# Column-grouped attention values, an expert bias added by VectorE, and fewer waits on TensorE in an attention and mixture-of-experts kernel

## The chip, the cores and the metric

The kernel runs as one program on one core of one Trainium2 chip. The metric is the device time of that core in microseconds (us), the median over several runs. The engines are TensorE (PE in the profile, its weight loads PEld), VectorE (DVE), ScalarE (ACT), GpSimd (POOL) and SyncE (SP, which here only starts DMAs).

## The reference

The input `x` has 16 batches of 128 rows and 256 features, the context `ctx` has the same shape, and all is f32.

1. Cross attention: `q` from the layer-normed `x`, `k` and `v` from `ctx`, 16 heads of width 16, two masks, softmax over 128 keys, `out = prob @ v`, added to `x`.
2. Feed-forward, on the layer-normed result: a shared GEGLU expert (256 to 2x512 to 256) for every row, and 12 routed GEGLU experts (256 to 2x768 to 256), of which each row takes its best two: `yE = act @ We2 + be2`, weighted by the softmax of the two router logits. Both are added to `x`.

## The kernel before

**Number format.** Each large product is made of three f32r products of high and low halves: ScalarE copies a result into a `..h` tile (the high half), VectorE subtracts to get the `..l` tile (the low half). The product of probabilities and values is a plain f32 product.

**Order.** The order on each engine is written out by hand, with semaphores between engines. Three stages follow one another:

- *Attention*, eight pairs of batches. In `pair`, TensorE does for pair p the end of batch `prev` = 2p-1 and the whole of `cur` = 2p: it transposes four heads of probabilities at a time (`prob_transposes`, L594, into `ps_t`), ScalarE copies them to `probT` (`prob_copy`, L985), and `values` (L605) multiplies them with the values of the head. Between these pieces it does the projections of the next pair (`put("k")`, `"q"`, `"v"`, `"xT"`, L519 and L531), the router of an earlier pair (`"r"`, `"l"`) and the scores (`scores`, L577 and L583). The scores use four groups of 32 rows of the array at once. Pairs 0 to 6 split `values` into four pieces with other work between them; in pair 7 and after it (`last_pair` and the code behind it) a whole batch of 16 heads is done in one piece, for three batches. `norm` (L1332, L1334) on VectorE reads `ps_o`, divides by the denominator, which is column 17 of a head's result, and frees `ps_o` for the next batch.
- *Router end and first half of the shared expert* (`chunk_ups`, `chunk_down`, with the tables that say which expert each slot of 128 rows belongs to).
- *Slots*, 43 of them, each 128 rows of one expert. TensorE's order in `tile(s)`: for each of three pieces, two transposes of the hidden rows of slot s-1 (`hid_transposes`, L806) and six products of 512 columns for slot s (`up`, L796); then two transposes of the input of slot s+1 (`x_slot`, L817); then the down product of slot s-1 (`down`, L829 and L830, six steps of a 512-column and a 256-column product), which ends with a product that adds the expert's bias `be2` (L831): its weights `sel_down` pick a row of `bias_tab`, and ScalarE makes `sel_down` for each slot (`pick_down`, L1129). The loop on TensorE holds ten slots per turn.

**Around the down product.** Its result lies in two halves of `ps_o`. Before: ScalarE copies the right half to `y_lo` (`y_low`, L1124), then VectorE adds the left half (`y_copy`, L1642) and signals `y_done`. VectorE's order in `tile(s)`, two slots per turn of its loop: read the ring place of slot s from a table in SBUF into a register (`value_load`, L1645), `hid_lo(s-1, 0)` (L1628), `add_bias(s, 0)` (L1619), `hid_lo(s-1, 1)`, `gate(s, 0)` (L1624), `add_bias(s, 1)`, `hid_lo(s-1, 2)`, `gate(s, 1)`, `add_bias(s, 2)`, `x_lo(s+1)` (L1633), `gate(s, 2)`, `y_copy(s-1)`. `down(s-1)` waits for all three `hid_lo(s-1, i)`.

The last part does the second half of the shared expert, gathers the slot results and stores.

Of the kernel before, what the change touches and what calls it, by code (L numbers as in the profile page):

```python
# [17 lines left out]
P = 128  # L18
B, S, D = 16, 128, 256
# [3 lines left out]
E = 12  # L23
# [11 lines left out]
VW, OW = HD + 1, 2 * HD  # L35
# [3 lines left out]
C_ID, C_UP = 0, P  # L39
C_EVEN = 2 * P  # L40
# [7 lines left out]
C_ALL = C_REGION + E  # L48
REGION = N
# [3 lines left out]
def build(nc, x_d, ctx_d, pad_d, sub_d, wq_d, wk_d, wv_d, bias_d, bst_d, tab_d, ws1_d, ws2_d, w1_d,  # L53
# [31 lines left out]
    ident_b = put("ident_b", [P, P], bf16)  # L85
    upper_b = put("upper_b", [P, P], bf16)
    ones_b = put("ones_b", [P, P], bf16)
    sel_v = put("sel_v", [P, P], f32r)
    sel_s = put("sel_s", [P, P], f32r)
    sel_down = put("sel_down", [P, P], f32r)  # L90
    wr = put("wr", [P, KC, E], f32)
    br = put("br", [P, E], f32)
    logits = put("logits", [P, TILES, E], f32)
# [22 lines left out]
    sel_ind = put("sel_ind", [P, SLOTS], f32)  # L116
# [42 lines left out]
    prob = [put(f"prob{i}", [P, 2, 4, P], f32, low) for i in range(2)]  # L159
    assert low[0] <= ring_at + 2 * SLOT_W * 4, low[0] - ring_at - 2 * SLOT_W * 4  # L160

# [8 lines left out]
    assert wk1[0] <= offset_of["hTh0"]  # L170

# [15 lines left out]
    up_bias = put("up_bias", [P, RING, 2 * HR], f32, ub)  # L187
# [20 lines left out]
    rt = [offset_of["up_bias"] + 2 * HR * 4]  # L208
    lg = put("lg", [P, TILES, E], f32, rt)
# [5 lines left out]
    ones_e = put("ones_e", [P, E], f32, rt)  # L215
    be = [offset_of["slot_r"]]
    base_e = put("base_e", [P, E], f32, be)
    assert rt[0] <= offset_of["mask_b"]
# [4 lines left out]
    assert rt[0] <= offset_of["up_bias"] + 2 * 2 * HR * 4  # L223
# [17 lines left out]
    def sem(name):  # L241
# [14 lines left out]
        "scores_ready", "shifted", "maxed", "exp_done", "pt_ready", "pt_copied", "pv_done", "normed"))  # L256
    added, idents_ready, setup_ready = sem("added"), sem("idents_ready"), sem("setup_ready")
    router_in = sem("router_in")
# [24 lines left out]
    y_ready, y_done, shared_bias_in, sel_down_ready = map(sem, (  # L283
        "y_ready", "y_done", "shared_bias_in", "sel_down_ready"))
# [21 lines left out]
    MASK_A, MASK_B = 2, 4  # L306
# [73 lines left out]
    with block:  # L380
# [3 lines left out]
        def _(sp):  # L384
            def load_ctx(pp):
# [7 lines left out]
            sp.dma_start(const[:, P:], const_d[:, P:]).then_inc(const_in, 16)  # L393
# [11 lines left out]
                         x_d[6 * P:, :].rearrange("(t p) d -> p t d", p=P)).then_inc(x_rest_in, 16)  # L405
            sp.dma_start(wr[:, :, :], wr_d.rearrange("(c p) n -> p c n", p=P)).then_inc(router_in, 16)
# [85 lines left out]
        def _(pe):  # L492
# [104 lines left out]
            def values(b, par, batch, groups=(0, 1, 2, 3)):  # L597

                for g in groups:
                    pe.wait_ge(pt_copied, batch * 4 + g + 1)  # L600
                    if g == 0 and not (isinstance(batch, int) and batch == 0):
                        pe.wait_ge(normed, batch)
                    for j in range(4):
                        h = 4 * g + j
# [40 lines left out]
            def last_pair(p, par):  # L645
# [9 lines left out]
                prob_transposes(b0, 0, 0, 1)  # L655
                scores(p, par, 1)
# [6 lines left out]
                prob_transposes(b0 + 1, 0, 0, 1)  # L663

            def pair(p, par, first, last):
# [33 lines left out]
                else:  # L699
                    prev = p * 2 - 1  # L700
                    put("r")
                    prob_transposes(prev, 0)
# [12 lines left out]
                    scores(p, par, 1)  # L715

# [68 lines left out]
            def up(s, i, place):  # L785

                if i == 0:
                    pe.wait_ge(xt_lo, s + 1)
                if isinstance(s, int) and s == 0:
                    pe.wait_ge(hidden, chunk(FRONT_G, 0) - 1)  # L790
                else:
                    pe.wait_ge(hid_done[i], s)
# [1293 lines left out]
```

## Time and profile before

| what | us |
|---|---|
| median of 3 runs (lowest to highest) | 623.46 (621.89 to 626.64) |
| the profiled execution, its own time | 626.71 |
| its span in the profile | 624.9 |
| PE busy | 593.1 |
| DVE busy | 441.2 |
| ACT busy | 274.5 |
| POOL busy | 365.5 |

The profile is of one execution, which was 3.25 us above the median of the runs; its span is 1.8 us shorter than its own time. Busy time is the time in which an engine had at least one instruction at work. Matmuls overlap one another in the records, so the chain of waits, not the mean duration, tells what one of them costs.

### The profile page before, as it was taken

The page shows a single profiled execution, that of the slowest core. Times are in us where ns is not written, and L with a number is a line of the kernel's source. Part 1 is how long each engine was busy: PE and PEld are TensorE (multiplying, and loading weights), DVE is VectorE, ACT ScalarE, POOL GpSimd, SP SyncE. Part 2 cuts the span into 40 slices and gives each one's busy share as a digit, 9 for nine tenths or more (in the row PEclk, how much of TensorE's full clock was granted, in tenths as well). Part 3 has the DMA queues.
Part 4 walks back from the last instruction along what each step waited for, and adds up shares of the span by engine and source line. Part 5 has one row for each costly group of instructions (what it writes and reads, how often), then busy time and mean ns, then how long its engine had stood idle before and what let it go on. Part 6 is the DMA issues. An engine that isn't in the chain of part 4 may idle for free.

```text
span 624.9 us, 13943 instructions
## 1 busy us (share of the span) xinstructions
PE 593.1 (95%) x4034; PEld 515.2 (82%) x4035; DVE 441.2 (71%) x975; ACT 274.5 (44%) x613; POOL 365.5 (58%) x419
## 2 busy tenths in 40 slices
PE   6899999999999987999999999999999999999995
PEld 5798988899879885778878888788887888889994
DVE  4788877877975765766666677677766667765777
ACT  3454555555453323444444444444444444444431
POOL 4254444430197685999874893978983982001773
PEclk8999999999886886999999999999999999999998
DMA  8952465657515233454653545446445331100443
GB/s 291 388 204 106 149 254 185 248 222 263 218 44 186 96 132 119 137 195 167 236 167 103 182 150 159 154 144 220 149 139 180 91 128 42 38 23 27 135 144 118
DMA packets 47619, 98.91 MB, mean 158 GB/s; under 512 B 4448, under 2 KB 23520, under 8 KB 47584
## 3 DMA queue, kind: packets, MB, share of 16 engines
q0 software_dynamic: 10976, 47.72, 23.2%
q1 hardware_dynamic: 36192, 50.41, 22.8%
q8 instruction: 21, 0.34, 0.2%
q10 hardware_dynamic: 416, 0.33, 0.2%
q14 instruction: 14, 0.11, 0.1%
HBM read 57.15 MB, written 39.19 MB: 154 GB/s over the span
## 4 chain that ended last, share of the span: by engine, by line
PE 86%; DVE 8%; issue 2%; ACT 2%; DMA 1%; POOL 0%; SPq 0%; ACTq 0%; DVEq 0%; POOLq 0%
PE ps_s L796 30%; PE ps_o L829 10%; PE ps_o L605 8%; PE ps_s L758 6%; PE ps_o L830 5%; PE ps_t L594 4%; PE ps_t L806 3%; PE ps_s L577 2%; PE ps_s L583 2%; PE ps_t L531 2%; PE ps_t L519 2%; PE ps_x L519 2%; PE ps_s L806 2%; PE ps_x L817 1%; DVE prob L1318 1%
## 5 line engine op out<-in xcount | busy, mean ns | idle before, releaser
L796 PE MATMUL ps_s<-ring,xTh 128*128 (+1 forms) x516 | 153.2, 419 | 0.5 <-DVE xTl L1633 0.5
L796 PEld LDWEIGHTS ps_s<-ring,xTh 128*128 128x128 f32 x516 | 89.1, 190 | 14.4 <-DVE xTl L1633 0.8
L1619 DVE TENSOR_TENSOR ag<-ps_s,up_bias 128x512 f32<-128x512 f32 x129 | 89.0, 690 | 12.5 <-PE ps_s L796 7.9
L829 PE MATMUL ps_o<-ring,hTh 128*128 x258 | 95.9, 409 | 0.8 <-issue 0.8
L1809 POOL TENSOR_TENSOR ring<-stage,ring 128x512 fp32r<-128x512 f32 x76 | 95.4, 1291 | 1.1
L796 PE MATMUL ps_s<-ring,xTl 128*128 (+1 forms) x258 | 80.9, 395 | 0.0
L830 PE MATMUL ps_o<-ring,hTl 128*128 x258 | 72.2, 280 | 0.0
L2025 POOL DMA_INDIRECT gath<-rows_out,idx_out x32 | 31.7, 990 | 65.9 <-DMA rows_out<-y_row 56.5
L1624 DVE TENSOR_TENSOR ag<-ag,ps_s 128x256 f32<-128x256 f32 x129 | 54.2, 420 | 16.1 <-ACT ps_s L1101 0.5
L1101 ACT ACTIVATE ps_s<-ag 128x256 f32<-128x256 f32 x129 | 50.2, 389 | 31.9 <-DVE ag L1619 30.5
L605 PEld LDWEIGHTS ps_o<-v_sb,probT 128*128 128x128 f32 x512 | 62.4, 194 | 0.1
L605 PE MATMUL ps_o<-v_sb,probT 128*128 128x17 f32 x512 | 61.8, 256 | 0.0
L985 ACT ACTIVATE probT<-ps_t 128x512 f32<-128x512 f32 x64 | 37.8, 597 | 52.1 <-PE ps_t L594 52.1
L796 PEld LDWEIGHTS ps_s<-ring,xTl 128*128 128x128 f32 x258 | 48.7, 189 | 11.4
L829 PEld LDWEIGHTS ps_o<-ring,hTh 128*128 128x128 f32 x258 | 48.5, 188 | 10.6 <-issue 1.1
L1642 DVE TENSOR_TENSOR y_row<-ps_o,y_lo 128x256 f32<-128x256 f32 x43 | 18.3, 425 | 54.9 <-ACT y_lo L1124 54.9
L1109 ACT ACTIVATE hTh<-ps_t 128x256 fp32r<-128x256 f32 x86 | 33.0, 384 | 54.0 <-PE ps_t L806 54.0
L1822 POOL TENSOR_TENSOR ring<-stage,ring 128x512 fp32r<-128x512 f32 x40 | 51.1, 1303 | 1.2
L1628 DVE TENSOR_TENSOR hTl<-ps_t,hTh 128x256 fp32r<-128x256 f32 x86 | 36.0, 419 | 21.3 <-issue 16.6
L758 PE MATMUL ps_s<-xgh,ring 128*128 128x256 f32 x256 | 50.5, 306 | 0.3
L830 PEld LDWEIGHTS ps_o<-ring,hTl 128*128 128x128 f32 x258 | 48.9, 189 | 0.0
L1803 POOL TENSOR_SCALAR ring<-stage 128x512 fp32r<-128x512 f32 x76 | 44.9, 619 | 0.4
(248 smaller groups left out, 1243.9 us busy)
## 6 DMA issues: line engine op xcount, KB each, us to landing
rows_in<-y_row SPq DMA_DIRECT2D x8, 3328.0 KB, 12.3
stage<-in_w POOLq DMA_DIRECT2D x12, 1536.0 KB, 6.8
stage<-in_w POOLq DMA_DIRECT2D x12, 768.0 KB, 5.5
up_bias<-in_bias POOLq DMA_DIRECT2D x12, 768.0 KB, 5.0
xrow<-rows_in SPq DMA_DIRECT2D x43, 128.0 KB, 2.7
rows_out<-y_row SPq DMA_DIRECT2D x43, 128.0 KB, 2.1
xn_all<-xn2p SPq DMA_DIRECT2D x8, 256.0 KB, 2.4
out<-x_all SPq DMA_DIRECT2D x16, 128.0 KB
```

The costliest lines, as they stand in the source:

```text
L605: last = pe_.matmul(ps_o[:, h * OW:h * OW + VW], probT[:, g, j, :], v_sb[par][:, b, h, :], start=True, stop=True)
L758: last = pe_.matmul(ps_s[:, c, half * D:(half + 1) * D], weights(place, off + k * 2 * HS + half * D + col, P), x[:, k, :], start=n == 0, s ...
L796: last = pe_.matmul(ps_s[:, i, :], x[:, c, :], weights(place, off + c * 2 * HR + i * 2 * D, 2 * D), start=n == 0, stop=n == 5)
L829: pe_.matmul(ps_o[:, :], hTh[i][:, c, :], weights(place, a, 2 * D), start=i == 0 and c == 0, stop=False)
L830: pe_.matmul(ps_o[:, 0:D], hTl[i][:, c, :], weights(place, a, D), start=False, stop=False)
L985: act.activation(probT[:, g, :, :], ps_t[:, bank, :].rearrange("p (j t) -> p j t", j=4), ACT.Identity).then_inc(pt_copied, 1)
L1101: act.activation(ps_s[:, i, D:2 * D], ag[i][:, 1, :], ACT.Gelu).then_inc(gelu_done[i], 1)
L1619: vec.tensor_tensor(ag[i][:, :, :].rearrange("p a n -> p (a n)"), ps_s[:, i, :], bias, ALU.add)\
L1624: vec.tensor_tensor(ag[i][:, 0, :], ag[i][:, 0, :], ps_s[:, i, D:2 * D], ALU.mult).then_inc(hid_done[i], 1)
L1803: last = pool.tensor_scalar(hi_ap[:, c:c + PIECE], src[:, c:c + PIECE], 1.0, 0.0, ALU.mult, ALU.add)
L1809: last = pool.tensor_tensor(lo_ap[:, c:c + PIECE], src[:, c:c + PIECE], hi_ap[:, c:c + PIECE].bitcast(f32), ALU.subtract)
L1822: last = pool.tensor_tensor(both[:, c:c + 2, 1, :], raw[:, c:c + 2, :], both[:, c:c + 2, 0, :].bitcast(f32), ALU.subtract)
```

## The change

Three things, with what goes with them:

- **Values.** The operands swap: the stationary operand is now the values of one head (128 x 32, padded with zeros from 17 to 32 columns), the moving one the probabilities (128 columns), and the result of head j of a group goes to partitions 32j to 32j+31 of `ps_o`. The result is then transposed: ScalarE copies `ps_o` to `outT` (`out_copy`), TensorE transposes it back in four pieces (`out_transposes`), and `norm` waits for these. `norm` and `residual` of `cur` move into the next pair on VectorE, and `norm` of `prev` moves behind a `softmax_max`; in pair 6 `out_transposes` takes the place of three filler products (`spin(3)`) and a wait.
- **Bias of the down product.** The product with `sel_down`, `sel_down` itself and `pick_down` go. The bias travels with `up_bias` (1792 instead of 1536 columns). `y_low` moves to VectorE, where it adds the bias to the right half; for its address it needs the ring place of slot s-1, so VectorE reads two table entries per slot (`ring_place`).
- **Waits.** TensorE drops waits that others imply: in `up`, `hid_transposes`, `x_slot` and two of three in `down`; the wait on `xt_lo` moves to the head of `tile`.

Beside these, tiles move in memory (`upper`, `logits` and others now lie in `xrow`), the second mask part takes batches 2 to 7 instead of 2 and 3, and `sums(1)` moves two steps ahead among the tables.

```diff
@@ TensorE
-                        last = pe_.matmul(ps_o[:, h * OW:h * OW + VW], probT[:, g, j, :], v_sb[par][:, b, h, :],
-                                          start=True, stop=True)
+                        last = pe_.matmul(ps_o[32 * j:32 * j + VW, g * P:(g + 1) * P], v_sb[par][:, b, 4 * g + j, :],
+                                          probT[:, g, j, :], start=True, stop=True)
+            def out_transposes(batch):
+                pe.wait_ge(ot_copied, batch + 1)
+                for g in range(4):
+                    last = pe_.transpose(ps_o[:, g * P:(g + 1) * P], outT[:, g * P:(g + 1) * P], ident)
+                last.then_inc(ot_ready, 1)
...
                     put("r")
+                    out_transposes(prev - 1)
                     prob_transposes(prev, 0)
...
                     scores(p, par, 1)
+                    out_transposes(prev)
...
                     put("R")
-                    pe.wait_ge(xb_free, index_of("L", p, first, last) - 1)
-                    spin(3, step_bank[bank_of("L", p, first, last)][:, 0:D])
+                    out_transposes(cur)
                     put("L")
...
             def up(s, i, place):
-                if i == 0:
-                    pe.wait_ge(xt_lo, s + 1)
...
-                else:
-                    pe.wait_ge(hid_done[i], s)
...
             def hid_transposes(s, i):
                 pe.wait_ge(hid_done[i], s + 1)
-                if not (isinstance(s, int) and s == 0):
-                    pe.wait_ge(ht_lo[i], s)
...
             def down(s, place):
-                for i in range(PIECES):
-                    pe.wait_ge(ht_lo[i], s + 1)
-                pe.wait_ge(sel_down_ready, s + 1)
+                pe.wait_ge(ht_lo[PIECES - 1], s + 1)
...
-                pe_.matmul(ps_o[:, 0:D], sel_down[:, :], bias_tab[:, :], start=False, stop=True)\
-                    .then_inc(y_ready, 1)
+                last.then_inc(y_ready, 1)
@@ ScalarE
+            def out_copy(batch):
+                sc.wait_ge(pv_done, batch * 4 + 4)
+                act.activation(outT[:, :], ps_o[:, :], ACT.Identity).then_inc(ot_copied, 1)
...
                     put("q")
+                    out_copy(prev)
                     exp(p * 4 + 1, 1)
...
                 prob_copy(cur, 3)
+                out_copy(cur)
                 put("xT", first)
                 exp(p * 4 + 2, 2)
                 exp(p * 4 + 3, 3)
...
             def tile(s, last=False):
-                pick_down(s - 1)
...
-                y_low(s - 1)
@@ VectorE
+            def y_low(s, place):
+                bias = up_bias[:, bass.ds(place, 1), 2 * HR:BIAS_W].rearrange("p o n -> p (o n)")
+                ve.wait_ge(y_ready, s + 1)
+                vec.tensor_tensor(y_lo[:, :], ps_o[:, D:2 * D], bias, ALU.add).then_inc(y_half, 1)
...
+            def ring_place(s):
+                return ve.value_load(tab_ring[0:1, bass.ds(s, 1)], min_val=0, max_val=RING - 1)
             def tile(s, par, turn, last=False):
-                place = ve.value_load(tab_ring[0:1, bass.ds(s, 1)], min_val=0, max_val=RING - 1)
+                prev, place = ring_place(s - 1), ring_place(s)
                 hid_lo(s - 1, 0)
...
                 gate(s, 2)
+                y_low(s - 1, prev)
                 y_copy(s - 1, par, turn)
```

## Rows read from the trace of the kernel before

**Rows 1.** The page: the chain that ended last, by engine

```profile
PE 86%; DVE 8%; issue 2%; ACT 2%; DMA 1%; POOL 0%; SPq 0%; ACTq 0%; DVEq 0%; POOLq 0%
```

**Rows 2.** Chain that ended last (start us, us, what): slot 3, a loop branch, a point seven slots apart

```profile
282.07 0.12 PE ps_o L831
282.19 0.22 PE ps_t L806 x2
...
287.37 0.23 PE ps_o L829
...
326.50 0.91 issue
...
417.18 1.50 PE ps_s L796 x6
...
468.67 1.50 PE ps_s L796 x6
```

**Rows 3.** VectorE in order of time, slots 3 and 4, with the idle time before each

```profile
282.74 0.42 DVE L1642 TENSOR_TENSOR y_row<-ps_o,y_lo 128x256 f32<-128x256 f32 x1 [1.26 <-ACT y_lo L1124]
283.79 0.42 DVE L1628 TENSOR_TENSOR hTl<-ps_t,hTh 128x256 fp32r<-128x256 f32 x1 [0.62 <-issue]
...
290.10 0.42 DVE L1642 TENSOR_TENSOR y_row<-ps_o,y_lo 128x256 f32<-128x256 f32 x1 [1.24 <-ACT y_lo L1124]
290.84 0.42 DVE L1628 TENSOR_TENSOR hTl<-ps_t,hTh 128x256 fp32r<-128x256 f32 x1 [0.32 <-issue]
```

**Rows 4.** The same on VectorE in slot 1, where `choice_weights` stands before the table read

```profile
266.83 0.42 DVE L1642 TENSOR_TENSOR y_row<-ps_o,y_lo 128x256 f32<-128x256 f32 x1 [1.27 <-ACT y_lo L1124]
...
269.12 0.42 DVE L1628 TENSOR_TENSOR hTl<-ps_t,hTh 128x256 fp32r<-128x256 f32 x1 [1.11 <-issue]
```

**Rows 5.** Chain that ended last, slot 1

```profile
266.31 0.22 PE ps_t L806 x2
...
272.26 0.49 PE ps_o L829
...
274.72 0.26 PE ps_t L806 x2
```

**Rows 6.** Source lines of the table reads, VectorE's all, TensorE's two of one slot (ns min/median/max, starts)

```profile
L1645 DVEq TENSOR_LOAD <-tab_ring x42: 300/306/554, 251.3 to 558.9; - x42
...
L858 PEldq TENSOR_LOAD <-tab_ring x1: 299/299/299, 287.8 to 287.8; - x1
...
L861 PEldq TENSOR_LOAD <-tab_need x1: 295/295/295, 288.5 to 288.5; - x1
```

**Rows 7.** Chain that ended last, one attention pair

```profile
96.57 0.44 PE ps_t L594 x4
97.01 0.80 PE ps_o L605 x8
97.81 0.62 PE ps_t L594 x4
...
101.38 0.91 PE ps_s L583 x21
102.29 0.60 PE ps_t L497 x4
```

**Rows 8.** TensorE in order of time, the scores of that stage

```profile
92.07 0.29 PE L583 MATMUL ps_s<-km_hi,q_lo 32*128 32x256 f32 x4
92.19 0.29 PE L583 MATMUL ps_s<-km_lo,q_hi 32*128 32x256 f32 x4
```

**Rows 9.** Chain that ended last, pairs 6 and 7

```profile
170.08 1.30 PE ps_x L614 x6
...
175.44 3.48 PE ps_o L605 x32
```

**Rows 10.** ScalarE in order of time, the end of that attention pair

```profile
100.24 2.00 ACT L990 ACTIVATE prob<-prob 128x1024 f32<-128x1024 f32 x2
103.00 0.60 ACT L998 ACTIVATE xn2T<-ps_t 128x512 f32<-128x512 f32 x1 [0.76 <-PE ps_t L497]
```

More of the change, by code:

```diff
@@ L48 @@
 C_ALL = C_REGION + E
+C_UP = C_ALL
 REGION = N
@@ L159, in build @@
     prob = [put(f"prob{i}", [P, 2, 4, P], f32, low) for i in range(2)]
+    sel_v = put("sel_v", [P, P], f32r, low)
+    ident_b = put("ident_b", [P, P], bf16, low)
     assert low[0] <= ring_at + 2 * SLOT_W * 4, low[0] - ring_at - 2 * SLOT_W * 4
+    xr = [offset_of["xrow"]]
+    upper = put("upper", [P, P], f32, xr)
+    upper_b = put("upper_b", [P, P], bf16, xr)
+    ones_b = put("ones_b", [P, P], bf16, xr)
+    logits = put("logits", [P, TILES, E], f32, xr)
+    assert xr[0] <= offset_of["xrow"] + size([P, 2, D], f32)
     fr = [ring_at + ((RING - 1) * SLOT_W + 2 * (W1S + W2S)) * 4]
@@ L170, in build @@
     assert wk1[0] <= offset_of["hTh0"]
+    lg = put("lg", [P, TILES, E], f32, [offset_of["xn1"]])
     yl = [offset_of["y_lo"]]
@@ L186, in build @@
     xn2T = put("xn2T", [P, KC, 256], f32, pb)
-    up_bias = put("up_bias", [P, RING, 2 * HR], f32, ub)
+    outT = put("outT", [P, 4 * P], f32, pb)
+    up_bias = put("up_bias", [P, RING, BIAS_W], f32, ub)
     xgh = put("xgh", [P, KC, 2 * P], f32r, ub)
@@ L206, in build @@
     assert rt[0] <= offset_of["xgh"]
-    rt = [offset_of["up_bias"] + 2 * HR * 4]
-    lg = put("lg", [P, TILES, E], f32, rt)
+    rt = [offset_of["up_bias"] + BIAS_W * 4]
     eq = put("eq", [P, TILES, E], f32, rt)
@@ L829, in down @@
                         pe_.matmul(ps_o[:, :], hTh[i][:, c, :], weights(place, a, 2 * D), start=i == 0 and c == 0, stop=False)
-                        pe_.matmul(ps_o[:, 0:D], hTl[i][:, c, :], weights(place, a, D), start=False, stop=False)
-                pe_.matmul(ps_o[:, 0:D], sel_down[:, :], bias_tab[:, :], start=False, stop=True)\
-                    .then_inc(y_ready, 1)
+                        last = pe_.matmul(ps_o[:, 0:D], hTl[i][:, c, :], weights(place, a, D), start=False,
+                                          stop=i == PIECES - 1 and c == 1)
+                last.then_inc(y_ready, 1)
             def last_ranks():
@@ L1071, in pair @@
                 prob_copy(cur, 3)
+                if first:
+                    sc.wait_ge(masks_ready, 2)
+                out_copy(cur)
+                if first:
+                    sc.wait_ge(upper_in, 16)
+                    act.activation(upper_b[:, :], upper[:, :], ACT.Identity)
                 put("xT", first)
@@ L1117, in x_hi @@
                     .then_inc(xt_hi, 1)
-            def y_low(s):
-                sc.wait_ge(y_ready, s + 1)
-                if not (isinstance(s, int) and s == 0):
-                    sc.wait_ge(y_done, s)
-                act.activation(y_lo[:, :], ps_o[:, D:2 * D], ACT.Identity).then_inc(y_half, 1)
-            def pick_down(s):
-                if not (isinstance(s, int) and s == 0):
-                    sc.wait_ge(y_ready, s)
-                act.activation(sel_down[:, :], sel_ind[:, bass.ds(s, 1)].broadcast_to([P, P]), ACT.Identity)\
-                    .then_inc(sel_down_ready, 1)
             def tile(s, last=False):
@@ L1186, in _ @@
             chunk_gelu(FRONT_G, 1)
-            y_low(SLOTS - 1)
             chunk_gelu(FRONT_G, 2)
@@ L1229, in _ @@
             for par in range(2):
+                vec.memset(v_sb[par][:, :, :, HD + 1:VW], 0.0)
                 vec.memset(v_sb[par][:, :, :, HD:HD + 1], 1.0).then_inc(v_ones, 1)
@@ L1473, in pair @@
                 else:
+                    norm(p - 1, 0)
+                    residual(p - 1, 0)
                     put("l")
@@ L1493, in pair @@
                 softmax_add(p * 4 + 2, 2)
+                if not first:
+                    residual(p - 1, 1)
                 softmax_max(p * 4 + 3, 3, p * 2 + 1)
@@ L1502, in pair @@
                     row_numbers(0)
-                norm(p, 0)
-                residual(p, 0)
                 softmax_max(p * 4 + 4, 0, p * 2 + 2)
-                put("L")
+                if "L" in todo:
+                    norm(p, 0)
+                    residual(p, 0)
+                    put("L")
             each_pair(ve, pair)
@@ L1762, in _ @@
             chunk_gate(FRONT_G, 1)
+            y_low(SLOTS - 1, ring_place(SLOTS - 1))
             y_copy(SLOTS - 1, (SLOTS - 1) % 2, (SLOTS - 1) // 2)
```

68 lines of the change are left out of this document (31 added, 37 removed).

## The prediction

> **What bounds the kernel now.** Of the busy times, TensorE's is 593 of 625 us and VectorE's 441. The chain of waits is TensorE for 86% [rows 1], so the first question is what each edit does to TensorE's stream, and the second, since VectorE is next, how far TensorE's stream is from waiting for VectorE.
>
> In a slot the chain is TensorE alone [rows 2]: from the first transpose of one slot to that of the next in slot 3 it runs without a gap, and seven slots later in the loop take (468.67 - 417.18) / 7 = 7.36 us each. The bias product at its end is 0.12 us. So TensorE's waits are already over when it reaches them; taking them out can give back only what lies hidden inside a group of products; I allow 0.05 us a slot, an estimate.
>
> Then VectorE in the same slots [rows 3]. The slot's last sum, `y_copy`, starts at 282.74; the next instruction, the first `hid_lo`, only at 283.79, 1.05 us later, and one slot on at 290.84 after 290.10, 0.74 us later (every second slot has the loop's branch in it). The idle time there is marked as issue: it is the table read. How much of it TensorE can bear is shown by one slot that had more of it [rows 4, 5]: in slot 1 three small instructions delay `hid_lo` until 2.29 us after `y_copy`, the down product starts 3.14 us after `hid_lo`, and that slot takes 274.72 - 266.31 = 8.41 us. There VectorE's path, not TensorE's, was the longer one, and it adds up: 0.52 (266.31 to `y_copy`) + 2.29 + 3.14 + 2.46 (down product until the next slot) = 8.41. Put the usual 1.05 or 0.74 in the place of 2.29 and the same path gives 7.17 or 6.86, against 7.36 of TensorE. VectorE's path is thus only 0.2 to 0.5 us from deciding.
>
> **The slot loop, part by part.**
> Removed: the bias product, 0.12 us, and at most 0.05 us of waits: TensorE's own path becomes 7.36 - 0.17 = 7.19 us. ScalarE's two instructions lie in its idle time and give nothing by themselves.
>
> Moved: `y_low` goes from ScalarE to VectorE. `y_copy` waited for it before, 1.24 to 1.27 us idle [rows 3, 4], so its duration is on the path either way: it starts 0.52 us after the down product's end now. On VectorE it needs its address from a register before it starts; I add 0.12 us, an estimate between 0 and the 0.20 that still leaves one instruction's start-up. New: 0.64.
>
> Added: a second table read at the head of VectorE's `tile`. One read is 0.30 us by itself [rows 6], but it blocks with its address and bounds work around it: TensorE does two in a row in the same loop, and their starts are 287.8 and 288.5, 0.7 us apart [rows 6]. VectorE's own gap says the same (0.74 from `y_copy`'s start, where `y_copy` itself needs 0.42 and the read is not hidden). So + 0.70; bounds 0.30 (the load alone) and 0.74. Behind it on VectorE stand `hid_lo`, `add_bias` and `gate`, and behind these the down product.
>
> The Trainium skill bears on this: the page "DMA: Bandwidth & Descriptors", section "Latency and other measured facts", gives a floor of about 600 ns for a `tensor_load` and says it is usually spread over four unrolled steps. By that the second read would be 0.6; the trace has 0.30 for the load and 0.7 for the block.
>
> The wait for the down product gets shorter by one semaphore instruction, some 0.10 of the 3.14, and the product by 0.12 of 2.46. VectorE's path is then
> slots with the branch: 0.64 + 1.05 + 0.70 + 3.04 + 2.34 = 7.77,
> slots without: 0.64 + 0.74 + 0.70 + 3.04 + 2.34 = 7.46.
> Both are longer than TensorE's 7.19, so the mean slot becomes 7.62 instead of 7.36: + 0.26 over some 37 slots = + 9.6. Slot 1 gets + 0.6. The four slots in which TensorE is held up by some 0.9 us at its own loop's branch [rows 2] stay with TensorE and get - 0.17 each, together - 0.7. Sum of the loop: + 9.5.
>
> **The attention values.** Before, 8 products (4 heads, each f32 product is two passes) take 0.80 us in the chain [rows 7], 0.10 each, though only 17 columns pass: 4 transposes take 0.44, 0.11 each, so the load of 128 x 128 weights sets the pace. After, a pass moves 128 columns. Filler products of 256 f32 columns took 1.30 / 6 = 0.217 [rows 9], so 128 columns are 0.108. What counts is how many of them run at once. Nothing in this trace uses column groups; the nearest rows are the scores, which use row groups: four start together and the next four 0.12 us later [rows 8], fully parallel. But their order is one product in each group in turn. Here the two passes of one head stand side by side, on the same group and the same output, and matmuls are seen to start in the order in which they are issued; so the second pass of a head can overlap only with the first pass of the next. Four heads then take 5 x 0.108 = 0.54.
> Changing between the whole array and groups costs too: 24 score products are six such steps, 0.72, but take 0.91, and the four transposes behind them take 0.60 instead of 0.44 [rows 7]. That is 0.35 per change there and back; with weights of 32 columns I take 0.27. An isolated group of four heads: 0.54 + 0.27 = 0.81 against 0.80, nothing gained, 52 times. Bounds: fully parallel 2 x 0.108 + 0.27 = 0.49 (- 0.31 each), one at a time 8 x 0.108 + 0.27 = 1.13 (+ 0.33). In three batches the 16 heads are in one piece, 3.48 us now [rows 9]: 17 x 0.108 + 0.27 = 2.11, - 1.4 each, - 4.1.
>
> The page "TensorEngine Tiling (Array Packing)" of the Trainium skill, section "Key Properties", says that a change of tiling mode drains the engine, which the 0.35 us agree with. The page "TensorE: Matmul & The Clock Gate", Part 3, gives a speedup of 2.38 for three column groups with one product each; by that the piece of four heads would be about 0.36 plus the change, 0.63, and 52 of them - 9.
>
> Added on TensorE: four transposes per batch, 16 x 0.46 = + 7.4. ScalarE's copy in front of them (0.60) is beside other work for `prev`. For `cur` it stands in front of `xT` and the two exponentials, so `xn2T` [rows 10] comes 0.5 us later, and the keys' product, which waits for it, too; the transposes fit into that same time, so this costs once, not twice. VectorE's moved `norm` and `residual` fall into gaps of its own. The spin of 1.30 us goes, the wait beneath it (a copy of 0.6) stays: - 0.6.
> Sum of attention: 0 - 4.1 + 7.4 - 0.6 = + 2.7.
>
> **Costed at nothing:** the larger bias transfer (GpSimd's queue prefetches an expert ahead), zeroing of `v_sb` (VectorE waits there for the first input), the later load of `upper`, the table order, the mask part that moves from pair 1 to pair 0. Each would be under 0.7 us if its cover were gone.
>
> **Sum:** + 9.5 + 2.7 = + 12.2 on the execution's own 626.7, 638.9. It was 3.25 above the median; on the median 623.5 the same sum gives 635.7, and I predict 636.
>
> **Rivals.**
> 1. *The table read is cheap* (the two loads overlap or the second costs 0 to 0.30). For it: the load itself is 0.30. Against: TensorE's 0.7 spacing. VectorE's path is then 7.37 and 7.06 at most, TensorE's 7.19 decides, the loop gives - 3 to - 7, the whole 618 to 625.
> 2. *Column groups run four at a time.* For it: the scores' rows. Against: the order of passes. 39 isolated groups x - 0.31 = - 12.1 (13 of the 52 gain nothing, because the transposes behind them wait for ScalarE's copy, 0.62 against 0.44 [rows 7]), the three batches - 7.1: attention is - 12.4, the whole 620, 612 to 626. This is the case that the transposed form is made for; with a free change of mode it reaches 612.
> 3. *Both:* 598 to 612, faster by 2 to 4%. This is the other side: it decides as soon as the second read costs under 0.3 and the passes of different heads fill all four groups.
> 4. *Column groups don't overlap at all:* 52 x 0.33 + 0.7 in place of - 4.1: 642 to 660.
>
> **How the numbers follow.** No change can be told within about 1%, 617.2 to 629.7. Forecast (loop slower, two passes at a time), 628 to 642: 0.46. Rival 1: 0.14. Rival 2: 0.18. Rival 3: 0.10. Rival 4: 0.12. Faster is rival 3 and the low ends of rival 2 (0.07) and rival 1 (0.03): 0.20. Same is the rest of these two (0.22) and the low end of the forecast (0.04): 0.26. Slower: 0.54. The range leaves out most of rival 3 and half of rival 4: 611 to 648; the forecast's own range is 628 to 642.
>
> **What would show it.** In the slot loop: the distance of `y_copy` and first `hid_lo` 0.7 us longer; the chain passing through VectorE in nearly every slot; a wait ahead of L829's successor of 0.2 to 0.5 us; slots of 7.5 and 7.8 in turn. In attention: a group of eight passes from its first to the next instruction in 0.8 us, starts 0.11 apart; three batches at 2.1 us instead of 3.5. I am wrong if slots are 7.2 us (rival 1) or if the passes of four heads start within 0.02 us of each other (rival 2).

## The result, and the profile after

Beside one another on the same chip, 42 runs each, the kernel before took 623.19 us in the median (619.01 to 629.03) and the changed one 627.2 us (624.91 to 629.57). The ratio is 1.0062 [1.0047, 1.0076]: 0.6% slower, within the 1% that was called the same. The forecast was 636 with 611 to 648 around it; the measured time lies in that range, 0.8 us under the forecast's own range of 628 to 642. The profiled execution of the changed kernel took 625.53 us, with a span of 623.7 us.

The page of the changed kernel, busy times and the chain that ended last by engine; against [rows 1] the second line says most: TensorE had 86% of the chain, VectorE 8% and GpSimd (POOL) 0%.

```profile
PE 574.2 (92%) x4049; PEld 464.1 (74%) x4050; DVE 451.5 (72%) x1019; ACT 255.9 (41%) x543; POOL 366.6 (59%) x419
PE 62%; DVE 18%; issue 8%; POOL 5%; DVEq 4%; ACT 2%; DMA 1%; SPq 0%; ACTq 0%; POOLq 0%
```

TensorE is busy 19 us less than before (593.1), and the time is longer: it now waits. Where, is told by three marks, the same in both kernels: the first product of an expert (`up`, slot 0), the first and the last of the 43 `y_copy` on VectorE, and the end. The first mark closes attention, router and the shared expert's first half; from `y_copy` to `y_copy` lie 42 slots. Each kernel was profiled a second time.

| us | first `up` at | 42 slots | after the last `y_copy` |
|---|---|---|---|
| before | 244.02 | 312.69 | 52.70 |
| before, second profile | 238.42 | 313.67 | 52.75 |
| after | 232.68 | 322.99 | 52.58 |
| after, second profile | 233.67 | 323.25 | 52.58 |

So two large movements nearly cancel: the loop loses 10.3 and 9.6 us, what lies ahead of it gains 11.3 and 4.8 us, the end is the same within 0.2 us.

**The slot loop.** The chain that ended last in the changed kernel from the end of one down product to the next (start us, us, what), to be held against [rows 2], where TensorE runs without a gap:

```profile
271.02 0.13 PE ps_o L837
271.19 0.07 DVEq L1648
271.31 0.44 DVE y_lo L1648
271.84 0.07 DVE y_row L1655
...
272.36 0.34 DVEq L1658
272.74 0.19 DVEq L1658
273.11 0.78 DVEq L1658
...
274.56 0.69 DVE ag L1627
275.27 0.40 ACT ps_s L1122
...
276.04 0.68 DVE ag L1627
276.72 0.34 DVE hTl L1636
...
277.19 0.49 PE ps_o L836
```

L1658 is `ring_place`, and it stands there twice, load and bounds work each time; DVEq is VectorE's sequencer. The chain leaves TensorE at the end of the down product (271.15), goes through `y_low` (L1648), `y_copy` (L1655), the two reads, `add_bias` and `hid_lo` and comes back to TensorE at the next down product (277.19). Here the loop's branch (L1747) and a long second read, 0.78, are in it too. VectorE in order of time has the distance that was asked for, one slot without and one with the branch:

```profile
280.23 0.42 DVE L1655 TENSOR_TENSOR y_row<-ps_o,y_lo 128x256 f32<-128x256 f32 x1
281.60 0.42 DVE L1636 TENSOR_TENSOR hTl<-ps_t,hTh 128x256 fp32r<-128x256 f32 x1 [0.95 <-issue]
...
287.65 0.42 DVE L1655 TENSOR_TENSOR y_row<-ps_o,y_lo 128x256 f32<-128x256 f32 x1
289.52 0.42 DVE L1636 TENSOR_TENSOR hTl<-ps_t,hTh 128x256 fp32r<-128x256 f32 x1 [1.45 <-issue]
```

From `y_copy` to the first `hid_lo` it is 1.37 and 1.87 us, where [rows 3] have 0.74 and 1.05: 0.63 and 0.82 more. The slots are 7.4 and 7.9 us in turn, 322.99 / 42 = 7.69 in the mean against 312.69 / 42 = 7.45.

**Attention.** The same chain in the attention pair of [rows 7], changed kernel:

```profile
84.25 0.36 PE ps_o L611 x8
84.61 0.90 PE ps_x L526 x6
...
85.62 0.35 PE ps_o L611 x8
85.97 0.97 PE ps_s L584 x4
...
87.86 0.59 PE ps_o L619 x4
...
92.56 1.21 DVE nmax L1317
...
93.89 1.24 DVE prob L1324
...
95.25 1.03 PE ps_s L584 x4
```

L611 is `values`: eight passes take 0.35 us, not 0.80 [rows 7]. The projections behind such a group (L526) take 0.90 for six instead of 0.81: that is the price of the change back to the whole array. L619 is `out_transposes`. And between 90.3 and 95.1 the chain lies on VectorE, where the chain of before had TensorE alone in this part of the pair. TensorE in order of time (idle time before the instruction and who ended it in brackets) shows two such waits near the end of the pair:

```profile
92.06 0.42 PE L611 MATMUL ps_o<-probT,v_sb 128*32 128x128 f32 x8
92.89 0.66 PE L601 MATMUL ps_t<-const,prob 128*128 128x128 f32 x4 [0.41 <-ACT probT L994]
...
95.25 1.03 PE L584 MATMUL ps_s<-mask_b,ident_b 128*128 x4 [0.41 <-DVE prob L1324]
```

A pair, from the scores at 78.5 (before) and 74.7 (after) to those two batches on, takes 21.84 us before and 20.54 after. A whole batch in one piece, 3.48 us before [rows 9], is now

```profile
175.00 1.08 PE L611 MATMUL ps_o<-probT,v_sb 128*32 128x128 f32 x32
```

In the records of its passes the first four start at 175.004, 175.010, 175.017 and 175.024, the next four 0.11 to 0.13 us later. That is the sign that the prediction named for its rival 2. Which head a record belongs to isn't in the trace; group_major below shows that passes of one column group start 0.109 us apart, so the four that start together have to be one of each head.

### The profile page after: what moved, and what is told of

Read it like the earlier page. It is cut to its first block, busy times and chain, and to the rows that moved or that the text cites. A ratio compares the mean times of both kernels' runs of the same rounds, so it can differ in the third digit from the quotient of the medians.

```text
span 623.7 us, 13837 instructions
## 1 busy us (share of the span) xinstructions
PE 574.2 (92%) x4049; PEld 464.1 (74%) x4050; DVE 451.5 (72%) x1019; ACT 255.9 (41%) x543; POOL 366.6 (59%) x419
## 4 chain that ended last, share of the span: by engine, by line
PE 62%; DVE 18%; issue 8%; POOL 5%; DVEq 4%; ACT 2%; DMA 1%; SPq 0%; ACTq 0%; POOLq 0%
PE ps_s L809 18%; PE ps_o L836 11%; PE ps_s L774 5%; PE ps_o L837 5%; DVE ag L1627 4%; DVEq L1658 3%; PE ps_t L601 3%; PE ps_t L817 3%; DVE prob L1324 2%; POOL rows_in L1930 2%; DVE nmax L1317 2%; PE ps_s L584 2%; PE ps_x L526 2%; PE ps_s L590 2%; PE ps_t L526 2%
## 5 line engine op out<-in xcount | busy, mean ns | idle before, releaser
L836 PE MATMUL ps_o<-ring,hTh 128*128 x258 | 96.1, 411 | 7.1 <-DVE hTl L1636 7.1
L1627 DVE TENSOR_TENSOR ag<-ps_s,up_bias 128x512 f32<-128x512 f32 x129 | 88.1, 683 | 3.8 <-PE ps_s L809 3.1
L774 PE MATMUL ps_s<-xgh,ring 128*128 128x256 f32 x256 | 47.2, 291 | 0.3
L1317 DVE TENSOR_REDUCE nmax<-ps_s 128x8 f32<-128x1024 f32 x32 | 39.0, 1218 | 10.1 <-PE ps_s L590 8.9
L601 PE MATMUL ps_t<-const,prob 128*128 128x128 f32 x256 | 40.7, 287 | 5.4 <-ACT probT L994 3.4
L1324 DVE TENSOR_TENSOR prob<-ps_s,nmax 128x1024 f32<-128x1024 f32 x32 | 39.1, 1222 | 6.7 <-PE ps_t L601 5.9
```

What stands on the lines that cost most here:

```text
L601: last = pe_.transpose(ps_t[:, bank, j * P:(j + 1) * P], prob[g // 2][:, g % 2, j, :], ident)
L774: last = pe_.matmul(ps_s[:, c, half * D:(half + 1) * D], weights(place, off + k * 2 * HS + half * D + col, P), x[:, k, :], start=n == 0, s ...
L836: pe_.matmul(ps_o[:, :], hTh[i][:, c, :], weights(place, a, 2 * D), start=i == 0 and c == 0, stop=False)
L1317: vec.tensor_reduce(nmax[:, :, :], group_scores(n), AX.X, ALU.max, negate=True).then_inc(maxed, 1)
L1324: vec.tensor_tensor(prob[n % 2][:, :, :, :].rearrange("p a j t -> p j a t"), src, nmax[:, :, :].rearrange("p j (a o) -> p j a o", o=1).bro ...
L1627: vec.tensor_tensor(ag[i][:, :, :].rearrange("p a n -> p (a n)"), ps_s[:, i, :], bias, ALU.add)\
```

## The experiments

The theory that came out of the two profiles: the loop loses its time to the second table read in front of `hid_lo`; attention gains because four column groups work at once; and what that gain lacks is TensorE waiting for ScalarE and VectorE. Its rivals: in the loop, `y_low` on VectorE costs it and not the read; in attention, the gain is the clock's, or that of the moved mask and tables. Each expectation says in its own numbers what it sets against what.

### One part alone: slot_part and attention_part

slot_part is the changed kernel with the old values: no `out_transposes` and no `out_copy` at any place, and `norm` and `residual` where they were:

```diff
-                        last = pe_.matmul(ps_o[32 * j:32 * j + VW, g * P:(g + 1) * P], v_sb[par][:, b, 4 * g + j, :],
-                                          probT[:, g, j, :], start=True, stop=True)
+                        h = 4 * g + j
+                        last = pe_.matmul(ps_o[:, h * VW:h * VW + HD + 1], probT[:, g, j, :], v_sb[par][:, b, h, 0:HD + 1],
+                                          start=True, stop=True)
...
-                    out_transposes(prev)
```

> The change with its attention part undone (values as before, 128 x 128 weights; no transposes back), the slot part and the tile layout kept. Theory 1 (the two parts are large and opposite): the slot loop alone costs what the traces show between the first and the last slot, 317.3 against 306.8 us, so this kernel is 10 us slower than before, about 633. Theory 2 (the parts are both small, and the gain ahead of the loop comes from the moved mask and tables): within 3 us of before, and the time ahead of the first slot 11 us shorter than before. Slots of 7.4 and 7.95 us in turn under theory 1.

attention_part is the changed kernel with the old slot part, `y_low` and `pick_down` on ScalarE and one `ring_place` a slot:

```diff
-                pe.wait_ge(ht_lo[PIECES - 1], s + 1)
+                for i in range(PIECES):
+                    pe.wait_ge(ht_lo[i], s + 1)
+                pe.wait_ge(sel_down_ready, s + 1)
...
+                pe_.matmul(ps_o[:, 0:D], sel_down[:, :], bias_tab[:, :], start=False, stop=True)\
+                    .then_inc(y_ready, 1)
```

> The change with its slot part undone (bias product, ScalarE's y_low and pick_down, all waits as before), the attention part kept. Theory 1: 11.5 us faster than before, about 612, slots of 7.36 us; eight value passes in 0.35 us of the chain. Theory 2: within 3 us of before. My prediction on record had + 2.7 for this part; that would be about 626.

| run | median us (n) | ratio to before | first `up` at | 42 slots |
|---|---|---|---|---|
| slot_part | 636.48 (4) | 1.0221 [1.0144, 1.0298] | 240.16 | 323.51 |
| attention_part | 617.72 (4) | 0.9888 [0.9818, 0.9958] | 235.5 | 312.90 |

In the 42 slots the two parts don't touch one another: slot_part has the loop of the changed kernel and attention_part that of before. The medians give + 13.9 and - 4.8 against the 622.54 beside them, + 9.1 in sum where the whole change has + 4.0; the ratios of neighbouring runs give + 2.2% and - 1.1%, sum + 1.1% with an interval of about 1% either way, against + 0.6%. So they add up only within that interval. The change of attention alone makes this kernel faster, the change of the slots alone slower. Both took longer than was expected of them, 636.5 instead of 633 and 617.7 instead of 612.

The scores stand in every kernel and mark the attention stage: from those of the second batch to those of the fourteenth it took 129.4, 130.9, 130.8 and 130.9 us in the four profiles with the old values (before, before_again, slot_part, before_waits_out), and 121.6 to 123.0 in the eight (those of the runs below among them) that have the changed kernel's attention there, at a granted clock of 0.99 or 1.00 in all of them. That is a gain of 6 to 9 us, and it isn't the clock's. Nor is it that of the moved mask and tables, for slot_part keeps these and has 130.8.

### The second read: read_late and three_reads

read_late takes the second read away from the head of `tile` and lets VectorE do it where it is idle, in front of `y_low`, which waits for the down product anyway:

```diff
-                prev, place = ring_place(s - 1), ring_place(s)
+                place = ring_place(s)
...
-                y_low(s - 1, prev)
+                y_low(s - 1, ring_place(s - 1))
```

> The change with one edit: the second table read of a slot (ring place of slot s-1) stands behind gate(s, 2), just ahead of y_low, instead of at the head of VectorE's tile. Theory 1a (the second read at the head is what makes the loop longer): VectorE's path loses 0.64 to 0.9 us per slot, TensorE's own 7.2 us decide, the loop shrinks by some 0.47 x 42 = 20 us, the whole is about 608. Theory 1b (y_low on VectorE and y_copy behind it are what costs): only what the read adds above that, under 5 us gained, above 620.

three_reads adds one more read that nothing needs:

```diff
                 prev, place = ring_place(s - 1), ring_place(s)
+                place = ring_place(s)
```

> The change with a third table read at the head of VectorE's tile, its value used in place of the second's. Theory 1a: reads don't overlap and each costs its full block of about 0.72 us on the path: 42 x 0.72 = + 30 us, about 657. Rival: reads overlap (0.3 for each further one) or hide behind another wait: + 13 us or less.

read_late took 610.14 us (4 runs), 0.9778 [0.971, 0.9847]; three_reads 654.82 (2 runs), 1.0496 [1.0403, 1.0588]. The 42 slots took 307.23 and 351.59 us. The third read costs (351.59 - 322.99) / 42 = 0.68 us a slot, all of it on the path; moving the second gives back (322.99 - 307.23) / 42 = 0.38 a slot, not 0.68, for then another path is the longest. VectorE in order of time, read_late, one slot with and one without the branch:

```profile
285.46 0.42 DVE L1648 TENSOR_TENSOR y_lo<-ps_o,up_bias 128x256 f32<-128x256 f32 x1 [0.76 <-PE ps_o L837]
285.99 0.42 DVE L1655 TENSOR_TENSOR y_row<-ps_o,y_lo 128x256 f32<-128x256 f32 x1
287.12 0.42 DVE L1636 TENSOR_TENSOR hTl<-ps_t,hTh 128x256 fp32r<-128x256 f32 x1 [0.70 <-issue]
...
293.17 0.42 DVE L1655 TENSOR_TENSOR y_row<-ps_o,y_lo 128x256 f32<-128x256 f32 x1
293.92 0.42 DVE L1636 TENSOR_TENSOR hTl<-ps_t,hTh 128x256 fp32r<-128x256 f32 x1 [0.33 <-issue]
```

The distances are 1.13 and 0.75 us, near those of before (1.05 and 0.74), and `y_low` with `y_copy` lies on VectorE as in the changed kernel. So it is the read and not the moved sum: the rival that blamed `y_low` is out, and so is the prediction's rival 1 (a cheap read). The chain of read_late is TensorE's again, with one thing left in every second slot:

```profile
285.30 0.22 PE ps_t L817 x2
...
292.48 0.41 PE ps_t L817 x2
...
299.88 0.22 PE ps_t L817 x2
```

The two transposes (L817) take 0.22 or 0.41 us, the slots 7.18 and 7.40.

### The waits: waits_back and before_waits_out

Nine waits a slot that others imply were taken out. waits_back is read_late with these put back, before_waits_out is the kernel before without them, with its bias product, its `sel_down` and its ScalarE copy kept. The edit, here as before_waits_out has it (its last line is at the head of `tile`):

```diff
-                if i == 0:
-                    pe.wait_ge(xt_lo, s + 1)
...
-                    pe.wait_ge(hid_done[i], s)
...
-                    pe.wait_ge(ht_lo[i], s)
...
-                    pe.wait_ge(xt_lo, s)
...
-                for i in range(PIECES):
-                    pe.wait_ge(ht_lo[i], s + 1)
+                pe.wait_ge(ht_lo[PIECES - 1], s + 1)
...
+                pe.wait_ge(xt_lo, s + 1)
```

> read_late with TensorE's implied waits of the slot loop put back as they were before. Theory 1 (TensorE's sequencer, not its array, is late after a slot in which VectorE decided, and each wait there is an instruction of 0.05 to 0.1 us): 0.05 to 0.15 us per slot longer, loop 2 to 6 us longer than read_late's 307.2, whole 612 to 616. Theory 2 (the waits cost nothing): loop 307 us, within 1 us.

> The kernel before with only TensorE's implied waits of the slot loop taken out (bias product, ScalarE's y_low and the values as before). Theory 1 (a wait costs an instruction of TensorE's sequencer, about 0.05 to 0.1 us, and the sequencer is nearly the bound): the usual slot falls from 7.36 to about 7.26, which is 7.14 of read_ahead plus 0.12 for the bias product; loop 4 us shorter, whole 619. Theory 2, of my prediction (the waits are hidden): 0 to 2 us.

waits_back took 617.98 us (10 runs), 0.9928 [0.9894, 0.9963], 7.8 us above read_late; 42 slots 314.99, 0.18 more for each. before_waits_out took 622.82 (10 runs), 0.9971 [0.9932, 1.0009], which can't be told from before; its 42 slots took 308.65 us in the profile against 312.69 and 313.67, 0.10 to 0.12 less for each, but it met the first `up` late, at 244.25. Where the waits sit can be read in the chain, first waits_back, then before_waits_out:

```profile
292.42 0.33 PE ps_t L822 x2
292.75 1.61 PE ps_s L812 x6
...
294.57 1.39 PE ps_s L812 x6
```

```profile
289.26 0.22 PE ps_t L801 x2
289.48 1.38 PE ps_s L793 x6
...
291.08 1.39 PE ps_s L793 x6
```

The first six products of a slot take 1.61 with the waits, 1.38 without; the later groups 1.39 either way. In [rows 2] the same group has 1.50. The two groups that follow it in the chain of the kernel before were not among those rows:

```profile
418.90 1.40 PE ps_s L796 x6
...
420.52 1.39 PE ps_s L796 x6
```

The cost was thus to be read in the profile of before, 0.11 us, in the first group of a slot. That the products have caught up with TensorE's sequencer there is an explanation and was not shown. Why the cost is 0.18 in one kernel and 0.10 in the other stays open, and the 0.10 rests on the profiles alone.

### The order of the passes: group_major

In the three whole batches the changed kernel goes through the heads of one group, and so from column group to column group. group_major does all four products of one column group, then the next:

```diff
             def values(b, par, batch, groups=(0, 1, 2, 3)):
...
+                if len(groups) == 4:
+                    pe.wait_ge(pt_copied, batch * 4 + 4)
...
+                    for j in range(4):
+                        for g in range(4):
+                            last = pe_.matmul(ps_o[32 * j:32 * j + VW, g * P:(g + 1) * P], v_sb[par][:, b, 4 * g + j, :],
+                                              probT[:, g, j, :], start=True, stop=True)
```

With it the piece also waits for all four copies of `probT` before its first product; that moves its start, not the time between its own passes.

> The change, but where a batch's 16 heads are multiplied in one piece (three batches), in the order head 0 of each group, head 1 of each group, and so on, so that eight passes in a row go to the same column group. Theory 1 (matmuls start in the order of issue and overlap only with a neighbour on another column group): about 32 x 0.108 = 3.5 us for each of these pieces instead of 1.0 to 1.5. Theory 2 (TensorE or the compiler puts them into another order, so the order in the kernel doesn't matter): the pieces take what they take in the change.

One run, 627.18 us. TensorE in order of time, a whole batch:

```profile
178.69 2.46 PE L611 MATMUL ps_o<-probT,v_sb 128*32 128x128 f32 x32 [0.25 <-ACT probT L1004]
```

The same 32 passes take 2.46 us (2.67 at most in the three batches) instead of 1.08. So they run side by side because neighbouring products lie in different groups, which is the mechanism of rival 2. But 2.46 is neither the 3.5 of one pass after the other nor 1.08: in the records the passes of one group start 0.109 us apart, and the first of the next group starts beside the fifth of the group before it. It looks as if products for a free column group pass a few that wait for theirs, three at most here. In the changed kernel's order such a short look ahead is just enough: for four heads to start together, the fourth has to pass the second passes of the three before it. The page "TensorE: Matmul & The Clock Gate" of the Trainium skill, Part 3, says that only weight loads are pulled ahead and that matmuls start strictly in the order of the program; if the program's order is what reached the engine, these records don't agree (178.69 to 181.15 us). Whether the chip does this at run time or the compiler has put the passes in another order before was not tried.

### What limits the pair: back_twice and residual_first

back_twice is read_late with each `out_transposes` done twice, 0.43 us more of TensorE for each batch:

```diff
-                for g in range(4):
+                for g in (0, 1, 2, 3, 0, 1, 2, 3):
```

> read_late with the four transposes back of each batch done twice. If TensorE decides the attention stage after the change, each batch gets 0.44 us longer, 7 us in all, whole 617. If VectorE and ScalarE decide most of it there, much of that is hidden: 2 to 4 us, whole 612 to 614.

residual_first is read_late with VectorE's `residual(p - 1, 1)` one step earlier, out of the stretch of the chain at 90 to 92 us:

```diff
+                if not first:
+                    residual(p - 1, 1)
                 if isinstance(p, int) and p == PAIRS - 2:
                     choose(1, 0)
                 softmax_add(p * 4 + 2, 2)
-                if not first:
-                    residual(p - 1, 1)
```

> read_late with VectorE's residual(p-1, 1) put ahead of softmax_add(2), as it was before, instead of between it and softmax_max(3). In the change's trace the chain goes through VectorE there (about 5 of 20.6 us of a pair), and residual fills 1.1 us of it, while VectorE idles 0.6 us ahead of softmax_add. Theory 1: 0.4 to 0.5 us less per pair, 2 to 3 us in all. Theory 2 (the idle time ahead of softmax_add is too short, the exponentials then come late): no gain or a loss up to 2 us.

back_twice took 614.35 us (2 runs), 0.9848 [0.9806, 0.9889], 4.2 us above read_late, of 16 x 0.43 = 7 us that were added; its pair (mean of four) is 21.30 instead of 20.60, 0.7 of the 0.87 added. So TensorE still decides most of a pair, and some of the added work lies in its waits. residual_first took 612.3 us (4 runs), 0.9822 [0.9748, 0.9897]; its pair is 20.49, 0.1 shorter, where 0.4 to 0.5 was expected, and the whole not shorter than read_late. The step wasn't worth anything: `prob` (L1324) then waits behind the residual instead. In its chain VectorE then has instruction behind instruction from 90.1 us to the next scores at 96.1, which speaks for the sum of VectorE's work between two scores as what keeps the pair, not this one's place.

Behind the fourteenth batch a third engine comes in, and no run was made on it. From its scores to the first `up` the changed attention took 85.0 and 86.1 us in the two profiles of the changed kernel (84.0 to 87.2 in all ten with the new values), the old one 81.1 to 88.1 in four. So this stretch gained nothing that shows, although its three whole batches have 1.08 instead of 3.48 us or more each. The chain of the changed kernel points to a cause:

```profile
158.61 2.32 DMA xn_all<-xn2p
...
168.84 3.73 POOL ring L1821 x6
172.64 6.21 POOL ring L1827 x5
...
191.46 0.96 POOL rows_in L1930
...
192.74 0.73 POOL rs L1815
```

From 161 to 193.5 it lies on GpSimd, which writes rows out (`rows_in`, 0.96 us each and 0.30 between two), converts weights (`ring`) and only behind them takes the inverse root (`rs`) that the layer norm on VectorE, and then TensorE, wait for. The chains of the four kernels with the old values have nothing of GpSimd in this stretch. group_major agrees: its three batches cost TensorE 4.4 us more than the changed kernel's, GpSimd is out of its chain, and its time is the same (one run).

### The best order: read_ahead

read_ahead goes one step on from read_late: the next slot's ring place is read in the same idle time and handed on, so that nothing at all stands between `y_copy` and `hid_lo` except at the loop's turn; the turn holds eight slots in place of two.

```diff
-                y_low(s - 1, ring_place(s - 1))
+                following = ring_place(s + 1) if ahead else None
+                y_low(s - 1, ring_place(s - 1) if prev is None else prev)
...
+            run(3, 6, 1)
+            with ve.Fori(0, 4) as i:
+                run(i * 8 + 9, 8, i * 4 + 4)
```

The first line is read_late's, which this edit starts from.

> read_late with VectorE's loop of two slots made a loop of eight (six slots ahead of it written out), and the ring place of the next slot read ahead of y_low too, so that no table read and no branch stands at the head of seven slots in eight. Theory 1 (TensorE then decides alone and its sequencer has time): slots of 7.14 us, loop 301 to 303 us, whole about 605. Theory 2 (alternate slots of 7.35 us have another cause, in TensorE's own stream): loop 307 us as in read_late, or longer by 1 us stalls where the longer code is fetched.

608.73 us (4 runs), 0.9771 [0.9696, 0.9845]; 42 slots 304.80. It is 1.4 us under read_late in the median, which 4 runs each can't tell apart; in the profiles the loop is 2.4 us shorter. VectorE in order of time:

```profile
292.56 0.42 DVE L1655 TENSOR_TENSOR y_row<-ps_o,y_lo 128x256 f32<-128x256 f32 x1
292.90 0.41 DVE L1636 TENSOR_TENSOR hTl<-ps_t,hTh 128x256 fp32r<-128x256 f32 x1
293.64 0.69 DVE L1627 TENSOR_TENSOR ag<-ps_s,up_bias 128x512 f32<-128x512 f32 x1 [0.32 <-PE ps_s L809]
```

`hid_lo` follows 0.34 us behind `y_copy`, and now VectorE waits for TensorE (0.32 before `add_bias`). The usual slots are 7.14 us (291.89 to 299.03), TensorE's own path, for which the prediction had 7.19. The loop was expected at 301 to 303 us and the whole at about 605; what is above 42 x 7.14 = 299.9 lies in slot 1 (8.79) and in four slots at the turns of TensorE's own loop (7.69 to 8.41).

### The same kernels again: before_again and after_again

> The kernel before once more, for a second profile: the first was of an execution 3 us above the median of 42. If its excess lies ahead of the slot loop, this one has the loop at 312.7 us as before and a first slot that begins 2 to 5 us earlier than 244.0, and the medians (+ 4 us for the change) and the profiles (- 1 us) agree.

> The changed kernel once more, for a second profile: loop 323.0 us again to within 1 us, first slot at 232.7 to within 2 us (its 42 times spread over 4.7 us where the kernel before has 10).

One run each: 622.38 and 626.8 us. Their marks stand in the first table. The kernel before spreads more than the changed one (10 us against 4.7 over 42 runs), and its two profiles show where. Up to the scores of the last batch they agree (179.24 and 180.44 us), then one needs 64.8 us to the first `up` and the other 58.0. The windows of 160 to 244 us (columns: window, its length, busy time with the number of instructions of PE, PEld, DVE, ACT and POOL, granted clock, share and GB/s of DMA), first before, then before_again:

```profile
160.00:244.00 84.00, 74.37 (x554) 68.48 (x551) 59.23 (x171) 32.62 (x57) 54.48 (x59) 0.82 0.35 121
```

```profile
160.00:244.00 84.00, 73.54 (x575) 68.04 (x574) 62.22 (x177) 33.52 (x59) 59.62 (x67) 0.90 0.39 134
```

The same twelve products of the shared expert in the chain of each:

```profile
202.39 2.75 PE ps_s L758 x12
```

```profile
199.31 1.53 PE ps_s L758 x12
```

The granted clock over these products is 0.50 in one and 1.00 in the other, which are the two levels, 1.2 and 2.4 GHz. So the gain ahead of the loop has to be read up to the last scores: - 8.5 us in the first profiles (179.24 to 170.71), - 12.2 in the second (180.44 to 168.25). Behind them the stretch took 64.8 and 58.0 us before, 62.0 and 65.4 after. From the fourteenth to the last scores the granted clock differs too (0.85 in one profile of the changed kernel, 1.00 in the other), so the steadiest reading is the one from the second to the fourteenth scores, - 7.8 and - 9.0 us; what lies behind them is GpSimd's chain and the clock together, and these profiles don't part the two.

## Why the prediction was half right

**What bounds the kernel, and the loop: right.** The forecast was + 9.5 us for the loop from VectorE's path, and + 10.3 and + 9.6 were measured. Term by term: the second read 0.70 in the sum, 0.63 and 0.82 in the changed kernel, 0.68 as a third read; `y_copy` at 0.64 after the down product, 0.69 measured (271.15 to 271.84); from the first `hid_lo` to the down product 3.04, 2.97 measured in the same chain (274.22 to 277.19); slots of 7.77 and 7.46 in turn, measured 7.9 and 7.4; TensorE's own path 7.19, measured 7.14 in read_ahead. The page "DMA: Bandwidth & Descriptors" of the Trainium skill, whose 600 ns were set beside it, comes near the 0.68 of the whole block, though the load alone has about 0.31 at this place too.

**The waits: mis-sized.** 0.05 us a slot were allowed for them; before_waits_out shows 0.10 and waits_back 0.18. It cost the sum little, since VectorE's path decided and TensorE's was only the loser. It could have been found in the chain of before: a slot's first group of six products has 1.50 [rows 2], the two behind it 1.40 and 1.39.

**The values: wrong, and this is the step that failed.** The prediction said that "matmuls are seen to start in the order in which they are issued; so the second pass of a head can overlap only with the first pass of the next", and so took 0.81 us for a group of four heads and 2.11 for a whole batch. The records show four starts within 0.02 us, 0.35 us for the group and 1.08 for the batch; group_major shows that this hangs on neighbours in different groups. With the 0.10 that the products behind a group take longer, a group costs 0.45 against 0.80. The size of a pass (0.108) was right, and the price of the change of mode nearly: 0.27 in the sum, 0.45 - 2 x 0.108 = 0.23 measured.

**Attention as a sum.** + 2.7 was forecast; attention_part alone measured - 1.1% [-1.8, -0.4], some - 7 us with an interval from - 11 to - 3, and the marks of the whole kernel give - 4.8 and - 11.3. Rival 2 had - 12.4. Its mechanism is the measured one; of its size a part is lost again, at two places. A pair gains on TensorE 8 x 0.445 = 3.6 in groups and gives back some 0.7 behind them and some 1.0 for two `out_transposes`, which leaves - 1.9. TensorE's busy time in the pair fell by 1.8 (21.51 to 19.70), but its idle time rose by 0.5 (0.33 to 0.84, now almost all in two waits, of 0.41 for `probT` and 0.41 for `prob`), and the pair got shorter by 1.3. With TensorE faster, ScalarE and VectorE came to decide a part of it; the prediction named such a wait in front of ScalarE's copy (13 groups of 52), not for VectorE. And the three whole batches, - 4.1 in the forecast and - 7.1 in rival 2, cut TensorE's work there to 1.08 us each but not the stage, whose chain there is now GpSimd's (read from the chain, not tried by a run). The prediction followed TensorE and VectorE and left GpSimd's path out.

**The sum.** Loop + 10 and front some - 6 give the + 4 of the medians. The front's - 6 is only what the medians leave when the loop's + 10 is taken off, a little less than the 8 to 9 us that the profiles show up to the fourteenth scores. The forecast's two large terms were 0.5 and some 9 us off, and the attention term had the wrong sign; that the measured time still fell inside the stated range is owed to the width of the range, and so to luck. The chances of four groups at once (0.18 for rival 2, 0.10 for rival 3) were too low for what the scores [rows 8] already showed: four groups at once in the very next stage.

## What to carry to other kernels

A read of a table into a register stops its engine for some 0.7 us with the work around it: look for the place where that engine waits anyway, and put the read there rather than at the head of the iteration; here that one line was worth 2.7% (627.2 to 610.1 us). When an engine is made faster or relieved, add up the path of the next one first: VectorE's was 0.2 to 0.5 us a slot from deciding, and a single read turned a gain into a loss; in the last batches of attention GpSimd's took over what TensorE gained. Two parts of a change whose effects cancel look like no effect at all; run each alone, for the better kernel may be one half of each.

## What the runs showed of the hardware

- Passes on different column groups run four at a time although the two passes of one f32 product stand side by side in the program: 8 in 0.35 us, 32 in 1.08. In an order by column group 32 take 2.46 us, and the first pass of the next group starts beside the fifth of eight. Whether chip or compiler lets products pass one another is open.
- Going from column groups back to the whole array costs about 0.1 us in the products behind (0.90 or 0.91 for six instead of 0.81).
- Waits that are long over are not free on TensorE: nine of them cost 0.10 to 0.18 us a slot, and they show as a longer first group of products (1.50 or 1.61 instead of 1.39), not as a gap.
- A register read is serial: the second one made VectorE's distance 0.63 to 0.82 us longer, a third one the slot 0.68.
- GpSimd's indirect row writes take 0.96 us each with 0.30 between two, and eight in a row (182.5 to 192.4) hold up what stands behind them on that engine.
